# The last tile's tail of a four-layer kernel: halves, another engine for a norm, another order

## The diff under test

Only the end of the program is touched, from tile 3's projection on.

- The fillers of `hold_clock(3, 2)` stand behind tile 1's inner products, no longer ahead of them; the fillers behind them are spread in another way, and tile 2's second transposes stand ahead of its gate product.
- Tile 3's projection releases each half of 512 columns by itself; VectorE adds the halves in two instructions with a sum each, and ScalarE puts the two sums into one negative mean.
- Tile 3's norm is done by VectorE, as (x + nm) * rs, and GpSimd's product `nb` is not made for it.
- Tile 3's operands (`steps(h)` is 2 for the second set) are turned and copied in two halves, and each product waits for the first half at its start and for the second in its middle.
- The gated product is written as bf16 and clipped in place in bf16, in all tiles.
- ScalarE, no longer VectorE, rounds tile 2's second operand.
- VectorE's order: `result(1, 1)` moves behind `silu(2)`, `gate_values(3)` ahead of `product(2)`, `silu(3)` ahead of `find_scale(2, 2)`. GpSimd's `add_result(1, 1)` moves behind `weigh_up(3)`.

Left out below are the two new small tiles and hunks that only multiply a semaphore's count by `steps(h)`.

```diff
--- before.py
+++ after.py
...
@@ -236,9 +238,11 @@
         def out_tiles(b, g):
             return o_sb[b][:, g * HALF // 2:(g + 1) * HALF // 2].rearrange("p (i t) -> p i t", t=HD)
 
-        def turned(c, which, n):
-
-            return ps_bc[c][:, ffn_bank[c] + which % 2, 0:n // 2].bitcast(BF16)
+        def turned(c, which, cols):
+
+            if second[c] and cols.start:
+                return ps_bc[c][:, 1, 0:(cols.stop - cols.start) // 2].bitcast(BF16)
+            return ps_bc[c][:, ffn_bank[c] + which % 2, cols.start // 2:cols.stop // 2].bitcast(BF16)
 
         def pair(name):
             return [sem(f"{name}{i}") for i in range(2)]
@@ -282,6 +286,9 @@
         PAIRS = [slice(i * 2 * HD, (i + 1) * 2 * HD) for i in range(HEADS // 2)]
         QUADS = [slice(i * QUAD * HD, (i + 1) * QUAD * HD) for i in range(HEADS // QUAD)]
 
+        def steps(h):
+            return 1 + h
+
         def need(eng, s, value):
 
             if value >= 1:
@@ -417,7 +424,7 @@
                 if i == 1:
                     pool.wait_ge(scaled, 2)
                     G.tensor_tensor(gate_rs1[:, col], rs[i][:, col], tg_ffn0[:, :], ALU.mult).then_inc(gate_scaled, 1)
-                else:
+                elif i < 3 or n < B - 1:
                     G.tensor_tensor(nb[i][:, col], nm[i][:, col], rs[i][:, col], ALU.mult).then_inc(nb0_done[n] if i == 0 else nb_done[i], 1)
 
             def add_x(a):
...
@@ -461,17 +468,19 @@
             def clip(c):
                 h, i = second[c], nth[c]
                 pool.wait_ge(prod_done[h], i + 1)
-                G.tensor_scalar(inter[h][:, :], up_v[h], LIMIT, -LIMIT, ALU.min, ALU.max).then_inc(inter_done[h], 1)
+                G.tensor_scalar(inter[h][:, :], inter[h][:, :], LIMIT, -LIMIT, ALU.min, ALU.max).then_inc(inter_done[h], 1)
 
             def smooth_inner(c):
                 h, i = second[c], nth[c]
                 pool.wait_ge(inter_done[h], i + 1)
-                pool.wait_ge(qT_mm[h], 3 * i + 2)
+                pool.wait_ge(qT_mm[h], steps(h) * (3 * i + 2))
                 G.tensor_tensor(iq[h], inter[h][:, :], inv_i, ALU.mult).then_inc(iq_mul[h], 1)
 
             def add_result(c, n):
                 h, i = second[c], nth[c]
                 pool.wait_ge(scaled_out[h], 2 * i + n + 1)
+                if c == 1 and n == 1:
+                    pool.wait_ge(silu_done[1], 1)
                 half = slice(n * HALF, (n + 1) * HALF)
                 G.tensor_tensor(rows_x[c][:, half], scaled_down[h][:, half], rows_x[c][:, half], ALU.add).then_inc(out_ready[h], 1)
 
@@ -534,8 +543,8 @@
             rstd(3, 3)
             scale_up(3)
             weigh_up(2)
+            weigh_up(3)
             add_result(1, 1)
-            weigh_up(3)
             add_result(2, 0)
             add_result(2, 1)
             add_result(3, 0)
@@ -572,9 +581,17 @@
                 act.wait_ge(sum_done[i], n + 1 - (2 if i == 0 else 0))
                 A.activation(nm[i][:, n:n + 1], sums[i][:, n:n + 1], ACT.Copy, scale=-1.0 / T).then_inc(mean_done[i], 1)
 
+            def last_mean(part):
+                act.wait_ge(sum_done[3], B + part)
+                if part == 0:
+                    A.activation(last_nm[:, :], last_sum[:, :], ACT.Copy, scale=-1.0 / T).then_inc(mean_done[3], 1)
+                else:
+                    act.wait_ge(mean_done[3], B)
+                    A.activation(nm[3][:, B - 1:B], sums[3][:, B - 1:B], ACT.Identity, bias=last_nm[:, :], scale=-1.0 / T).then_inc(mean_done[3], 1)
+
             def spread(i, n):
 
-                act.wait_ge(mean_done[i], n + 1 - (2 if i == 0 else 0))
+                act.wait_ge(mean_done[i], n + 1 - (2 if i == 0 else 0) + (i == 3 and n == B - 1))
                 A.activation(passed[:, :], rows_x[n][:, :], ACT.Square, bias=nm[i][:, n:n + 1],
                              accum_out=ssq[i][:, n:n + 1]).then_inc(sq_done[i], 1)
 
@@ -662,12 +679,15 @@
 
             def copy_whole(c, which):
                 h, i = second[c], nth[c]
-                act.wait_ge(qT_mm[h], 3 * i + which + 1)
                 if which == 0:
                     need(act, down_mm[h], 2 * i)
                 if which == 2:
                     act.wait_ge(gate_mm[h], i + 1)
-                A.copy(wholeT[h][which], turned(c, which, INTER if which == 2 else T).bitcast(I16)).then_inc(qT_done[h], 1)
+                size = INTER if which == 2 else T
+                for n in range(steps(h)):
+                    cols = slice(n * size // steps(h), (n + 1) * size // steps(h))
+                    act.wait_ge(qT_mm[h], steps(h) * (3 * i + which) + n + 1)
+                    A.copy(wholeT[h][which][:, cols], turned(c, which, cols).bitcast(I16)).then_inc(qT_done[h], 1)
 
             def output_scale(c):
                 h, i = second[c], nth[c]
...
@@ -815,10 +835,11 @@
             keep_even(3, 3)
             output_scale(1)
             round_numbers(2, 0)
-            mean(3, 3)
+            last_mean(0)
+            last_mean(1)
             spread(3, 3)
             copy_whole(2, 0)
-            norm3(3)
+            round_numbers(2, 1)
             copy_whole(2, 1)
             round_numbers(3, 0)
             tanh_gate(2)
@@ -1005,7 +1026,11 @@
 
             def project_o(b):
                 pe.wait_ge(o_done, GROUPS * (b + 1))
-                halves(ps_bc[b], 0, wo, o_sb[b][:, :], proj_mm)
+                if b < B - 1:
+                    halves(ps_bc[b], 0, wo, o_sb[b][:, :], proj_mm)
+                else:
+                    for n in range(2):
+                        nc.tensor.matmul(ps_bc[b][:, n, :], wo, o_sb[b][:, n * HALF:(n + 1) * HALF], start=True, stop=True).then_inc(proj_mm, 1)
 
             def turn_whole(c, which):
                 h, i = second[c], nth[c]
@@ -1017,18 +1042,25 @@
                 elif c == 2:
                     pe.wait_ge(sum_done[3], 3)
                 count = NI if which == 2 else NCH
-                for j in range(count):
-                    mm = nc.tensor.transpose(turned(c, which, count * P)[:, j * P:(j + 1) * P],
-                                             whole[h][which][:, j * P:(j + 1) * P], ident_b)
-                mm.then_inc(qT_mm[h], 1)
+                size = count // steps(h)
+                for n in range(steps(h)):
+                    if n:
+                        need(pe, qT_done[h], steps(h) * (3 * i + which))
+                    part = turned(c, which, slice(n * size * P, (n + 1) * size * P))
+                    for j in range(size):
+                        mm = nc.tensor.transpose(part[:, j * P:(j + 1) * P],
+                                                 whole[h][which][:, (n * size + j) * P:(n * size + j + 1) * P], ident_b)
+                    mm.then_inc(qT_mm[h], 1)
 
             def gate_up(c, which):
                 h, i = second[c], nth[c]
                 w, done = ((wg, gate_mm[h]), (wu, up_mm[h]))[which]
-                pe.wait_ge(qT_done[h], 3 * i + which + 1)
+                pe.wait_ge(qT_done[h], steps(h) * (3 * i + which) + 1)
                 if c == 0 and which == 0:
                     pe.wait_ge(weights_in, 16 * 3)
                 for j in range(NCH):
+                    if h and j == NCH // 2:
+                        pe.wait_ge(qT_done[h], steps(h) * (3 * i + which + 1))
                     mm = nc.tensor.matmul(ps_bc[c][:, ffn_bank[c] + which, :], wholeT[h][which][:, j * P:(j + 1) * P], w[:, j, :],
                                           start=(j == 0), stop=(j == NCH - 1))
                 mm.then_inc(done, 1)
@@ -1047,9 +1079,11 @@
 
             def inner_down(c, n):
                 h, i = second[c], nth[c]
-                pe.wait_ge(qT_done[h], 3 * i + 3)
+                pe.wait_ge(qT_done[h], steps(h) * (3 * i + 2) + 1)
                 pe.wait_ge(prod_done[h], i + 1)
                 for j in range(NI):
+                    if h and j == NI // 2:
+                        pe.wait_ge(qT_done[h], steps(h) * (3 * i + 3))
                     mm = nc.tensor.matmul(ps_bc[c][:, ffn_bank[c] + n, :], wholeT[h][2][:, j * P:(j + 1) * P], wd[:, j, n * HALF:(n + 1) * HALF],
                                           start=(j == 0), stop=(j == NI - 1))
                 mm.then_inc(down_mm[h], 1)
@@ -1235,26 +1269,27 @@
             attend(3, 3, FRONT)
             turn_whole(1, 2)
             attend(3, 3, BACK)
-            hold_clock(3, 2)
             inner_down(1, 0)
             project_o(3)
             inner_down(1, 1)
+            hold_clock(3, 2)
             turn_whole(2, 0)
             hold_clock(4, WARM)
-            hold_clock(4, WARM)
+            turn_whole(2, 1)
             gate_up(2, 0)
-            turn_whole(2, 1)
             gate_up(2, 1)
             turn_whole(3, 0)
+            gate_up(3, 0)
+            turn_whole(3, 1)
             hold_clock(4, WARM)
-            turn_whole(3, 1)
-            gate_up(3, 0)
             gate_up(3, 1)
+            hold_clock(4, WARM)
             hold_clock(4, 3)
             turn_whole(2, 2)
```

(37 more changed lines are left out.)

## The computation

```python
# last step of the windowed attention: Wo @ attention + bo, per item (128 x 1024)
x = x + jnp.tanh(g_xattn[1]) * _pointwise(Wo, bo, out)
# feed-forward on layernorm(x): rows of 1,024, inner width 512
x_flat = layernorm(x).reshape(-1, 1024).astype(jnp.bfloat16)
def _dynamic_quant(x, inv_smooth):
    xs = x.astype(jnp.float32) * inv_smooth
    scale = jnp.maximum(jnp.max(jnp.abs(xs), axis=-1, keepdims=True) / 127.0, 1e-08)
    return jnp.clip(jnp.round(xs / scale), -127, 127), scale
qg, sg = _dynamic_quant(x_flat, inv_gate)
qu, su = _dynamic_quant(x_flat, inv_up)
gate_out = (qg @ w_gate.T) * sg * s_wgate
up_out   = (qu @ w_up.T) * su * s_wup
inter = jax.nn.silu(gate_out) * up_out
inter = jnp.clip(inter, -10.0, 10.0).astype(jnp.bfloat16)
qi, si = _dynamic_quant(inter, inv_inter)
x = x + jnp.tanh(g_ffn[1]) * (qi @ w_down.T) * si * s_wdown
```

## Baseline

| what | value |
|---|---|
| time, median of 3 runs | 244.27 us (244.08 to 248.42) |
| profiled execution: its time / span of its slowest core | 244.65 us / 242.8 us |
| spans of the 8 cores | 235.7 to 242.8 us |
| TensorE matmul busy | 215.9 us (89%) |
| TensorE weight loads busy | 145.5 us (60%) |
| VectorE busy | 145.1 us (60%) |
| ScalarE busy | 124.6 us (51%) |
| GpSimd busy | 78.9 us (33%) |

### Profiler output for the unedited kernel

The page is one execution under the profiler, slowest core; times in us unless marked ns, Lnnn a source line. Parts: engine busy times, 40 slices in busy tenths (PEclk is TensorE's granted clock), DMA queues, the critical chain, the costliest instruction groups (busy, mean ns, idle before and its releaser), DMA issues.

```text
span 242.8 us, 8403 instructions; the slowest of 8 cores (235.7 to 242.8 us)
## 1 busy us (share of the span) xinstructions
PE 215.9 (89%) x3757; PEld 145.5 (60%) x3757; DVE 145.1 (60%) x284; ACT 124.6 (51%) x195; POOL 78.9 (33%) x108
## 2 busy tenths in 40 slices
PE   5757979999999969999999999899999988897852
PEld 5245768754478767678468775357697665443320
DVE  0555357550068963248984247607998876578984
ACT  2141271825684815593368383786773524456430
POOL 1008354010104160202922520533603616346314
PEclk9997999999999997999999999999999999799999
DMA  6699994997730003940000000000001001010104
GB/s 162 197 317 334 288 321 110 163 143 150 263 85 4 3 7 114 312 141 3 4 3 3 5 3 0 0 0 3 5 4 41 13 4 47 5 46 0 43 0 173
DMA packets 9315, 21.35 MB, mean 88 GB/s; under 512 B 688, under 2 KB 4912, under 8 KB 8640
## 3 DMA queue, kind: packets, MB, share of 16 engines
q1 hardware_dynamic: 8848, 17.68, 22.9%
q0 software_dynamic: 432, 3.15, 7.9%
HBM read 21.87 MB, written 2.10 MB: 99 GB/s over the span
## 4 chain that ended last, share of the span: by engine, by line
PE 71%; DVE 9%; ACT 6%; issue 5%; DMA 4%; POOL 2%; SPq 1%; DVEq 0%; POOLq 0%; ACTq 0%
PE half_a L926 10%; PE half_b L980 9%; PE half_a L943 7%; PE half_b L1001 6%; PE half_a L838 5%; PE half_b L838 4%; DMA rows_x<-in_x 4%; PE half_a L980 3%; PE half_b L1032 3%; PE half_b L943 3%; PE half_a L882 3%; PE half_a L1001 2%; PE half_b L926 2%; PE half_a L871 2%; PE half_b L1053 2%
## 5 line engine op out<-in xcount | busy, mean ns | idle before, releaser
L980 PEld LDWEIGHTS half_b<-k_pad,q_exp 64*64 64x64 f32 x768 | 23.4, 135 | 4.7 <-issue 4.7
L433 POOL TENSOR_TENSOR probs<-probs,p_rs 128x512 f32<-128x512 f32 x12 | 12.5, 1047 | 40.5 <-DVE p_rs L1422 40.5
L980 PE MATMUL half_b<-k_pad,q_exp 64*64 64x32 f32 x768 | 24.8, 220 | 0.0
L413 POOL TENSOR_SCALAR ve<-ssq 128x1 f32<-128x1 f32 x14 | 3.0, 218 | 53.4 <-ACT passed L578 53.1
L1001 PE MATMUL half_b<-pT,v_exp 32*32 32x32 f32 x1536 | 17.1, 193 | 3.3 <-issue 2.4
L1001 PEld LDWEIGHTS half_b<-pT,v_exp 32*32 32x32 f32 x1536 | 15.1, 104 | 6.4 <-issue 5.5
L648 ACT ACTIVATE q_exp<-half_b,q_bias,q_scale 128x512 f32<-128x512 f32 x24 | 16.4, 791 | 2.9 <-PE half_b L838 2.9
L926 PE MATMUL half_a<-agk,norm_own 128*128 128x288 f32 x64 | 17.3, 424 | 0.0
L1300 DVE TENSOR_REDUCE k_nmax<-ctx_in 128x1 f32<-128x1024 f32 x4 | 4.9, 1215 | 19.4 <-DMA ctx_in<-in_ctx 19.4
L578 ACT ACTIVATE passed<-rows_x,nm 128x1024 f32<-128x1024 f32 x14 | 16.1, 1148 | 0.4
L838 PE MATMUL half_a<-ctx_in,const 128*128 128x512 f32 x28 | 13.8, 616 | 1.3 <-ACT v_pad L638 1.3
(11 more groups left out here) (239 smaller groups left out, 490.2 us busy)
## 6 DMA issues: line engine op xcount, KB each, us to landing
row_const<-in_rows SPq DMA_DIRECT2D x1, 2304.0 KB, 12.5
ctx_in<-in_ctx SPq DMA_DIRECT2D x4, 512.0 KB, 6.1
rows_x<-in_x SPq DMA_DIRECT2D x4, 512.0 KB, 15.5
agk<-in_AwT SPq DMA_DIRECT2D x2, 1024.0 KB, 13.8
bw<-in_BwT SPq DMA_DIRECT2D x1, 2048.0 KB, 15.6
out<-rows_x SPq DMA_DIRECT2D x8, 256.0 KB, 2.0
ctxT_own<-in_ctxT SPq DMA_DIRECT2D x3, 512.0 KB, 7.4
norm_own<-in_xT SPq DMA_DIRECT2D x3, 512.0 KB, 5.9
```

The costliest lines, as they stand in the source:

```text
L433: G.tensor_tensor(w, w, scale.unsqueeze(2).broadcast_to([P, TPB, 2 * HD]), ALU.mult).then_inc(w_done, 1)
L980: mm = nc.tensor.matmul(ps[c, i * 2 * HD:(i + 1) * 2 * HD], q_exp[b][c, t, :], k_pad[b % 2][c, t * HD:(t + 2) * HD], start=False, stop=(i ...
```

## On the chip

Run time went down by 1.2%.

The changed kernel takes 241.28 us (three executions: 241.03 to 241.29) against 244.08 and 244.27 us of the kernel before. The ratio is 0.9878, 95% interval 0.9849 to 0.9907: about 3.0 us faster, 1.2%. It lies inside the range of the prediction (240.9 to 244.5), with about twice the gain of its likeliest case. In the first four experiments so few others were left that no ratio is given, and the tail is read on cores that kept the full clock in it.

What follows compares the result with a forecast made beforehand. The prediction took the serial tail, then TensorE, as the bound: 2.5 us removed up to tile 3's scaled rows, 2.0 at its gated product, 1.5 at its down products, so 244.3 - 1.5 = 242.8 us, range 240.9 to 244.5.

Steps and rivals of the forecast that it cites:

- likeliest case: Whole kernel: 242.8 us predicted, with a chance of 0.91 for a time within 2% of the kernel before.
- The tail is serial, so a microsecond cut there shows: After the last attention matmul: almost every step waits for the previous, so cuts show unless another engine's queue takes them.
- Two fillers ahead of the projection cost 0.9 us: TensorE ahead of tile 3's projection: removing two fillers wins about 0.9 us by that stretch's 0.59 clock.
- Half the sum is hidden, 0.6 us: VectorE's sum of tile 3's projection: half, about 0.6 us, is hidden under the second projection matmul.
- The factor nb and the norm, 0.5 us each: Tile 3's norm: dropping GpSimd's nb wins 0.5 us, and norming on VectorE in 0.75 us wins another 0.5 us.
- GpSimd's sum of tile 1 delays the factors by 0.4 us: GpSimd ahead of tile 3's norm: its sum of tile 1 can delay the factors by 0.4 us, a loss.
- 2.5 us up to tile 3's scaled rows, 2.0 us at its gated product: Tile 3: 2.5 us removed up to its scaled rows; its gated product, at 231.72 us before, comes 2.0 us earlier.
- the forecast's own losses: Given back in the tail: tile 1's second result on VectorE's path, 0.75 us, and GpSimd's sum of tile 1, 0.4 us.
- Tile 2's gate product starts later, and TensorE becomes the limit: Tile 2's gate product starts at about 218.4 instead of 217.64 us; its products, transposes and tile 3's gate product limit.
- The down products of tile 3 start 1.5 us sooner: Tile 3's down products, at 236.42 us before: cheaper clips and half copy give 0.5 us, but TensorE leaves only 1.5.
- 244.3 - 1.5 = 242.8 us: Whole kernel: the down products' 1.5 us lead passes fully into the time, the rest unchanged.
- The strongest way to the other side: Between tile 2's transposes: the clock falls, 1.9 us product pairs take up to twice as long; time about 245.5 us.

Runs made afterwards that it cites:

- the first four experiments: Changed kernel unaltered (tail 27.27 us); kernel before with only bf16 product and clip (28.74); changed kernel with norm on ScalarE (28.36); with old engine orders (28.45).

## Looking back

### Why the prediction was right in direction and range and short in size

The main cause of the gain is a shorter way from tile 3's last attention step to its normalized rows, at a place where everything behind it waits: on cores at full clock the tail, from the start of VectorE's last `keep_odd` of tile 3 to the end of the last sum, fell from 29.00 to 27.26 us, in the same amount on every such core. Of these 1.74 us, 1.09 were won when the norm ended. Undoing one part at a time in the changed kernel cost 1.10 us (norm on ScalarE with GpSimd's extra factor), 1.19 us (the old orders of all engines) and 0.53 us (sum and projection whole); the bf16 product and clip alone, put into the kernel before, won 0.25 us. These add up to 3.07 us, more than 1.74, because the parts lean on each other. With the old orders the halves won nothing, since VectorE was still busy with tile 1 when the first half was projected: the sum ended at 4.02 us into the tail, against 3.89 in the kernel before and 3.31 in the changed one. And 0.42 of the norm's 1.10 us arose because ScalarE, asked to do the norm again, was still rounding tile 2's second operand, which the change had given to it.

Point by point:

- *The tail is serial, so a microsecond cut there shows.* Right. With the norm put back on ScalarE it ended 1.11 us later, and the tail grew by 1.10 us.
- *Two fillers ahead of the projection cost 0.9 us.* Wrong. At full clock the projection started only 0.15 us sooner in the tail (0.54 against 0.69 us), since it waits for the last `keep_odd` anyway. On the slowest core, where the clock had fallen, it started 0.74 us sooner but took 2.66 instead of 2.03 us and ended only 0.11 us sooner. The fillers' own time was priced as won, though the projection's data, or the clock, came no sooner.
- *Half the sum is hidden, 0.6 us.* Right in size: the sum ended 0.58 us sooner, and 0.53 us came back when it was made whole. It needed the move of tile 1's first result behind it, which the forecast did not name.
- *The factor nb and the norm, 0.5 us each.* Right: 0.62 us between GpSimd's `rs` and the norm fell to 0.04 us, and the norm went from 1.24 to 0.81 us. The 0.51 us of `nb` were not its own price, though: beside no VectorE instruction it took 0.19 us, and in the kernel before it ran beside VectorE's rounding of tile 2's second operand and ended 0.04 us behind it.
- *GpSimd's sum of tile 1 delays the factors by 0.4 us.* Right: in the changed kernel the squares were ready 5.02 us into the tail and the factors began at 5.42, when that sum was done. With the mean's second step (0.19 us) it took nearly all that the halves had won by then: the factors began only 0.08 us sooner than in the kernel before.
- *2.5 us up to tile 3's scaled rows, 2.0 us at its gated product.* Too much: 1.07 and 1.60 us. Of the first gap 0.75 us are the fillers, 0.4 us GpSimd's sum and 0.2 us the mean's second step. The step from 2.5 to 2.0 us does not follow from the forecast's own losses, 0.75 us for tile 1's second result on VectorE and 0.4 us for GpSimd's sum, which would leave 1.35 us. Behind the norm nothing was lost; 0.51 us were won. By VectorE's rows at full clock, tile 1's second result cost 0.73 us and the bf16 clip of tile 2 0.39 us more, and against them stand the rounding of tile 3's second operand, 0.72 us sooner done, the 0.48 us that VectorE no longer stands idle for GpSimd's product ahead of tile 3's silu, and 0.38 us because another instruction now stands between each silu and the product that reads it (0.05 us are small gaps). None of these three gains was in the forecast. The first pays for tile 1's second result: with that result ahead of the norm again, and GpSimd's sum of it beside the rounding again, the tail stayed at 27.26 to 27.27 us.
- *Tile 2's gate product starts later, and TensorE becomes the limit.* The first is right, by more than forecast (7.57 against 6.36 us into the tail, 1.21 us instead of about 0.8). The second is wrong except at the end. VectorE took the gate values at 9.91 instead of 10.99 us, after the product had ended at 9.46. Only tile 2's down products held anything back: tile 3's last transposes started 0.42 us after VectorE's rounding ahead of them had ended, against 0.05 us before.
- *The down products of tile 3 start 1.5 us sooner.* Right as a number in the tail, 1.58 us, and partly by luck: the lead at the gated product was forecast at 2.0 us with 0.5 us lost behind it, and it was 1.60 us with 0.02 us lost. Behind the down products the last sum was 0.15 us shorter.
- *244.3 - 1.5 = 242.8 us.* Short of 241.28 us. The mis-sized step is the last one, that the time would move by what the tail gives. The tail gave 1.74 us; the measured difference is 3.0 us, with 2.3 us at the least by its interval, which rests on three executions and two.

What the other 1.2 us are is not settled. The change touches the work ahead of the tail only by the bf16 product and clip of tiles 0 and 1, and with that alone tails began at 204.30 us in the mean of two cores at full clock, against 204.46 us of six in the kernel before; in the changed kernel itself they began at 204.53 and 204.91 us on the two cores whose mean granted clock was at least 0.995. In a second comparison, with the changed kernel whose second result of tile 1 and GpSimd's sum of it had their old neighbours and whose tail is the same 27.26 us, the mean over all cores fell by 1.79 us and the slowest core by 2.46 us. There the typical core gained what the tail gained, and the excess sits in which core is slowest. In the first comparison the mean over all cores was 236.7 us in the three executions of the changed kernel, against 237.5 us in the profiled execution of the kernel before, 0.8 us, while the slowest core fell from 242.8 us to 239.4 us in the mean. Tails began anywhere from 203.8 to 209.9 us on the eight cores of one execution of the kernel before, the latest two on the cores with the lowest granted clock. A few executions of such a maximum can differ by a microsecond by chance: seven executions of the kernel of the second comparison took 240.67 to 244.03 us. That chance made the 1.2 us is argued from this spread and not shown.

The strongest way to the other side, a fall of the clock between tile 2's transposes, did not happen here, but it is real: with tile 3's sum made whole in the changed kernel TensorE's wait there grew from 1.77 to 2.1 us, and the clock fell on six of eight cores and cost each 1.2 us. So the halved sum is worth more in time than its 0.53 us: the kernel with the whole sum took 244.13 us in the mean of nine executions, and a kernel with the tail of 27.26 us took 242.56 us in the mean of seven in the same set. On one core where the clock fell, the granted clock was 0.99 in the 4 us up to the transposes and 0.58 in the next 4 us, and the gate products took 3.17 us; they took 1.89 us on a core where it did not fall. In the Trainium skill, "TensorE: Matmul & The Clock Gate", section "What's actually happening", the engine's clock is 2.4 GHz when busy and half of that when idle. The 0.99 and 0.58 of the two stretches, and products at 1.89 and 3.17 us, agree with a first stretch at the upper and a second spent mostly at the lower level.

### What to carry to other kernels

Compare a stretch from a fixed event of each core to its end, on cores at full clock: the tail repeated within 0.04 us here, where the slowest core's span moved by microseconds for other reasons. Before a filler or a small operation is priced, ask what its successor waits for; removing two fillers gave 0.15 us at full clock because the projection's data were not there sooner. Ask too which engine a small operation shares its moment with: GpSimd's factor `nb` cost 0.51 us where VectorE rounded beside it and 0.19 us where it did not. And undoing one part of a change in which two parts swap engines also measures the clash that it makes. And in a serial tail the order of small side jobs on VectorE and GpSimd (here a result of an earlier tile) weighs as much as a faster operation, so each is to be put where its engine idles.

### What the runs showed of the hardware

- VectorE's rounding of 128x1024 float32 in SBUF took 0.75 us alone and 1.43 to 1.47 us on cores at full clock whenever GpSimd's sum had started just before it; a bf16 clip of 128x512 took 0.29 us alone and 0.81 us beside GpSimd's product. The product that reads PSUM stayed at 0.74 to 0.75 us in both cases. It goes both ways: GpSimd's power of one column (`rs`) took 0.55 us alone and 1.03 us while VectorE rounded, and its product of one column (`nb`) 0.19 and 0.51 us; in both cases it ended 0.04 us behind VectorE's rounding. The Trainium skill, "SBUF — State Buffer", section "Who interferes with whom", says that the two engines share a pair of ports and that for some VectorE operations whoever issues first holds it for a whole instruction. The trace agrees roughly: on core 4 before, GpSimd's sum ended at 218.17 us and the rounding at 218.72, 0.55 us behind it, somewhat less than the 0.75 us of a whole rounding. With the old orders in the changed kernel the trace does not agree on who holds on: GpSimd's `rs` had started 0.24 us ahead of VectorE's rounding, and yet the rounding took its usual 0.75 us and `rs` was the longer one.
- So the bf16 clip of tile 2, 0.14 us cheaper alone, was 0.38 us dearer in the changed kernel than the float32 clip of 0.43 us it replaced, by its place beside GpSimd.
- Where VectorE's silu (128x512) was followed at once by the product that reads its result, the product started 0.79 us after the silu; with another instruction between them, that one started 0.60 us after the silu. The silu itself took 0.68 to 0.69 us in all four cases.
- A wait of TensorE of 1.67 to 1.79 us at one place left the clock up on all eight cores in three profiles of kernels with the halved sum. After one of 2.1 us at the same place it fell on six of eight cores.
